# A graph layer's second filter matmul in two PSUM banks, its products and transposes one unit later

## The edit

The second layer writes to two PSUM banks in turn. After step 24 the product of a unit is made two steps behind the newest unit (one before), its transposes and weighing three (two before); at step 24 itself none is made. Targets and products have four places in SBUF. The bucket sums of all rounds but the last have one bank, so that a new sum opens only when the one before has been gathered; the second sum of a step comes behind the second layer, and its gather at the head of VectorE's next step. The transposes and the matmul of an h group share that one bank, the groups come every three steps (two before), and the windows reach new groups at half the pace. Round 0 is unrolled whole.

```diff
-PEEL_FIRST = 22
+PEEL_FIRST = 28
+SWITCH = 24
+H_EVERY = 3
...
-        hg = sb("hg", [LANES, 2, TILES_U, F])
+        hg = sb("hg", [LANES, RING, TILES_U, F])
...
-        p_w = ps("p_w", [F, TILES_U, LANES])
+        p_w = [ps(f"p_w{v}", [F, TILES_U, LANES]) for v in range(2)]
...
-        p_seg = [ps(f"p_seg{v}", [LANES, BANK]) for v in range(2)]
+        p_seg = ps("p_seg", [LANES, BANK])
+        p_sums = [p_seg, p_w[1][:, :, :].rearrange("p k n -> p (k n)")]
...
-            return 1 if p < H_ONE else min(n_h, H_AHEAD + max(0, p - H_LAND))
+            return 1 if p < H_ONE else min(n_h, H_AHEAD + max(0, p - H_LAND) // 2)
...
-            if st.i is not None or st.rnd > 0 or at < 0 or at % 2:
+            if st.i is not None or st.rnd > 0 or at < 0 or at % H_EVERY:
...
-                self.bank = (first_sum[rnd] + (j // 2 if pair else j)) % 2
+                self.last = rnd == rounds - 1
+                self.bank = j % 2 if self.last else 0
...
+            def behind(self, early):
+
+                if self.rnd == 0 and self.i is None and self.c <= SWITCH:
+                    return early if self.c < SWITCH else None
+                return early + 1
...
# ScalarE
-                wait_for(act, s_turn, n, 1, -1)
+                wait_for(act, s_turn, n, 1, 1 - RING)
...
-                if st.has(2):
-                    keys(st.at(2), st.ring(2), st.rnd_of(2))
-                    weigh(st.at(2), st.ring(2))
+                if back and st.has(back):
+                    keys(st.at(back), st.ring(back), st.rnd_of(back))
+                    weigh(st.at(back), st.ring(back))
                 if st.has(1):
-                    take_targets(st.at(1), st.v(1))
+                    take_targets(st.at(1), st.ring(1))
...
# VectorE
+                for it in st.items(2)[1:]:
+                    if it.closes:
+                        gather_sum(it)
...
-                if st.has(1):
-                    places(st.at(1), st.v(1), st.ring(1), st.i is None and st.rnd == 0 and st.c == mid_step + 1)
-                for it in st.items(1):
+                for it in st.items(1)[:1]:
                     if it.closes:
                         gather_sum(it)
                 if st.has(1):
+                    places(st.at(1), st.v(1), st.ring(1), st.i is None and st.rnd == 0 and st.c == mid_step + 1)
+                if st.has(1):
                     row_numbers(st.at(1), st.v(1), st.ring(1))
-                    product_of(st.at(1), st.v(1))
+                back = st.behind(1)
+                if back and st.has(back):
+                    product_of(st.at(back), st.v(back), st.ring(back))
...
# TensorE
-                wait_for(pe, s_prod, n)
-                pe.matmul(p_w[:, :, :].rearrange("f k e -> f (k e)"), w_f2[:, :], act1[:, v, :], start=True, stop=True).then_inc(s_w, 1)
+                wait_for(pe, s_prod, n, 1, -1)
+                pe.matmul(p_w[v][:, :, :].rearrange("f k e -> f (k e)"), w_f2[:, :], act1[:, v, :], start=True, stop=True).then_inc(s_w, 1)
...
-                if it.opens:
+                if it.last and it.bucket > 0:
                     wait_for(pe, s_agg, it.n, 1, -1)
+                elif it.opens:
+                    wait_for(pe, s_agg, it.n)
...
-                for it in st.items(1):
+                for it in st.items(1)[:1]:
                     bucket_sum(it)
-                if st.has(2):
-                    turn(st.at(2), st.v(2))
+                back = st.behind(2)
+                if back and st.has(back):
+                    turn(st.at(back), st.ring(back))
                 if st.has(1):
                     rank(st.at(1), st.ring(1), st.rnd_of(1), st.opens(1))
                     targets(st.at(1), st.pair(1), st.q(1), st.v(1))
                     filter2(st.at(1), st.v(1))
+                for it in st.items(1)[1:]:
+                    bucket_sum(it)
```

More of the change, by code:

```diff
@@ L232, in build @@
         hid = act1[:, :, 0:GROUP]
-        hid_lin = hg[:, :, :, :].rearrange("p b k f -> p b (k f)")[:, :, 0:GROUP]
+        hid_lin = hg[:, 0:2, :, :].rearrange("p b k f -> p b (k f)")[:, :, 0:GROUP]
         g_dst = sb("g_dst", [LANES, TILES_U], I32)
@@ L238, in build @@
         p_z = ps("p_z", [LANES, BANK])
-        p_w = ps("p_w", [F, TILES_U, LANES])
+        p_w = [ps(f"p_w{v}", [F, TILES_U, LANES]) for v in range(2)]
         p_h = ps("p_h", [F, TILES_U, LANES])
         p_m = ps("p_m", [LANES, TILES_U, F])
-        p_u = [p_w, p_h]
+        p_u = [p_w[0], p_h]
         p_pos = ps("p_pos", [LANES, BANK])
@@ L317, in h_bank @@
         def h_bank(g):
-            return p_seg[1][:, :].rearrange("p (k n) -> p k n", k=H_TILES)
+            return p_seg[:, :].rearrange("p (k n) -> p k n", k=H_TILES)
         def peel(rnd):
@@ L324, in h_ready @@
         def h_ready(p):
-            return 1 if p < H_ONE else min(n_h, H_AHEAD + max(0, p - H_LAND))
+            return 1 if p < H_ONE else min(n_h, H_AHEAD + max(0, p - H_LAND) // 2)
         def h_at(st, lag):
             at = st.c - H_FROM - lag
-            if st.i is not None or st.rnd > 0 or at < 0 or at % 2:
+            if st.i is not None or st.rnd > 0 or at < 0 or at % H_EVERY:
                 return None
-            g = H_AHEAD + at // 2
+            g = H_AHEAD + at // H_EVERY
             return g if g < n_h else None
@@ L572, in _ @@
                       allow_small_or_imprecise_dtypes=True)
-            pool.iota(win_limit[:, :], pattern=[[H_GROUP, n_pairs]], base=H_GROUP * (H_AHEAD - H_LAND) - WINDOW, channel_multiplier=0,
+            pool.iota(win_limit[:, :], pattern=[[H_GROUP // 2, n_pairs]], base=H_GROUP * H_AHEAD - H_GROUP // 2 * (H_LAND + 1) - WINDOW, channel_multiplier=0,
                       allow_small_or_imprecise_dtypes=True)
@@ L676, in transposed @@
                     act.wait_ge(s_hm, g - 1)
-                act.copy(hT[:, g % 2, :, :], p_seg[0][:, :].rearrange("p (k n) -> p k n", k=H_TILES)).then_inc(s_hTs, 1)
+                act.copy(hT[:, g % 2, :, :], p_seg[:, :].rearrange("p (k n) -> p k n", k=H_TILES)).then_inc(s_hTs, 1)
             def first_part(g):
@@ L768, in step @@
                     transposed(h_at(st, 2))
+                if h_at(st, 3) is not None:
+                    first_part(h_at(st, 3))
                 if h_at(st, 4) is not None:
-                    first_part(h_at(st, 4))
-                if h_at(st, 5) is not None:
-                    second_part(h_at(st, 5))
+                    second_part(h_at(st, 4))
                 if h_at(st, H_STORE) is not None:
@@ L787, in step @@
                     fill(2, st.c if st.i is None else st.i * BODY + st.c)
-                if st.chunk(2):
-                    act.wait_ge(s_prep, PREPS * (st.chunk(2) + 1))
-                    if st.chunk(2) == 1:
+                back = st.behind(2)
+                if back and st.chunk(back):
+                    act.wait_ge(s_prep, PREPS * (st.chunk(back) + 1))
+                    if st.chunk(back) == 1:
                         act.wait_ge(s_weights, 16)
-                if st.has(2):
-                    keys(st.at(2), st.ring(2), st.rnd_of(2))
-                    weigh(st.at(2), st.ring(2))
+                if back and st.has(back):
+                    keys(st.at(back), st.ring(back), st.rnd_of(back))
+                    weigh(st.at(back), st.ring(back))
                 if st.has(1):
-                    take_targets(st.at(1), st.v(1))
+                    take_targets(st.at(1), st.ring(1))
                 if st.has(0):
@@ L1007, in units_of, with product_of @@
                 dve.tensor_tensor(unit_hot[:, slot, :], pair_hot[:, 0, :], pair_hot[:, 1, :], ALU.add).then_inc(s_units, 1)
-            def product_of(n, v):
+            def product_of(n, v, slot):
                 wait_for(dve, s_hg, n, 1, 1)
                 wait_for(dve, s_w, n, 1, 1)
-                dve.scalar_tensor_tensor(hg[:, v, :, :], p_w[:, :, :], bias_w[:, :], hg[:, v, :, :], ALU.add, ALU.mult
+                dve.scalar_tensor_tensor(hg[:, slot, :, :], p_w[v][:, :, :], bias_w[:, :], hg[:, slot, :, :], ALU.add, ALU.mult
                                          ).then_inc(s_prod, 1)
@@ L1054, in gather_sum @@
                 rows = agg[:, bass.ds(first, it.wide), :]
-                new = p_seg[it.bank][:, 0:it.wide * NODE_P].rearrange("p (l n) -> p l n", n=NODE_P)
+                new = p_sums[it.bank][:, 0:it.wide * NODE_P].rearrange("p (l n) -> p l n", n=NODE_P)
                 if it.rnd == 0:
@@ L1076, in step @@
                     row_numbers(st.at(1), st.v(1), st.ring(1))
-                    product_of(st.at(1), st.v(1))
+                    product_of(st.at(1), st.v(1), st.ring(1))
                     smu(st.at(), st.v())
@@ L1118, in step @@
                     node_shift(H_AHEAD, n_h, H_AHEAD + 1)
[L1119 to L1122, removed]
+                if h_at(st, 5) is not None:
+                    third_part(h_at(st, 5))
+                if h_at(st, 3) is not None:
+                    rest_of_h(h_at(st, 3))
```

(30 more changed lines are left out.)

## The program it belongs to

```python
h = relu(layernorm(x)) @ W_in2f.T                        # 12500 nodes x 128
Wij = smu(f_ij @ W_f1.T + b_f1) @ W_f2.T + b_f2          # 400000 edges x 128, f_ij has 20 columns
Wij = Wij * rcut_ij[:, None]
x_ij = h[idx_j] * Wij                                    # idx_j = dst, sorted
agg = segment_sum(x_ij, idx_i, num_segments=12500)       # idx_i = src, in random order
out = x + smu(agg @ W_o1.T + b_o1) @ W_o2.T + b_o2
```

## The kernel as it stood

| | before |
| --- | --- |
| median of 3 runs | 4149.47 us (4145.04 to 4151.69) |
| profiled execution, its own time | 4144.69 us |
| profiled span | 4142.9 us |
| busy: PE / DVE / ACT / POOL | 3497.9 / 3780.7 / 2190.7 / 3048.8 us |
| share of the span: PE / DVE / ACT / POOL | 84% / 91% / 53% / 74% |

### One profiled run, no edit

One profiled execution on the slowest core, in us unless ns is written; L12 is line 12 of the kernel. 1 busy time (PEld: TensorE's weight loads), 2 busy tenths in 40 slices (PEclk: granted clock), 3 DMA queues, 4 the chain that ended last, 5 costly groups with the idle time before them and its releaser, 6 DMA issues.

```text
span 4142.9 us, 90216 instructions
## 1 busy us (share of the span) xinstructions
PE 3497.9 (84%) x19070; PEld 2321.5 (56%) x19070; DVE 3780.7 (91%) x13416; ACT 2190.7 (53%) x7302; POOL 3048.8 (74%) x3173
## 2 busy tenths in 40 slices
PE   6677668888888888888888899988889989998989
PEld 3344335555555555555555566655556666666658
DVE  8889779998899898999988999999999989999997
ACT  5577555555555555555555555555555545554543
POOL 5777777777777777777777777777777767777772
PEclk9999999999999999999999999999999999999999
DMA  8677656677665565665655666666656676676657
GB/s 210 161 176 187 168 145 187 185 190 188 187 168 160 161 162 162 163 161 163 164 160 159 174 194 188 186 190 167 167 167 183 198 174 190 190 210 181 192 165 233
DMA packets 467312, 736.89 MB, mean 178 GB/s; under 512 B 87264, under 2 KB 265802, under 8 KB 466880
## 3 DMA queue, kind: packets, MB, share of 16 engines
q1 hardware_dynamic: 299382, 461.45, 46.1%
q0 software_dynamic: 100000, 206.60, 14.5%
q10 hardware_dynamic: 67626, 65.48, 4.8%
HBM read 465.36 MB, written 267.82 MB: 177 GB/s over the span
## 4 chain that ended last, share of the span: by engine, by line
POOL 26%; DVE 22%; issue 20%; DMA 15%; PE 13%; ACT 2%; ACTq 1%; POOLq 1%; DVEq 0%; SPq 0%
POOL sorted_rows L598 26%; DMA sorted_rows<-msg,row_idx 14%; DVE product L1020 4%; DVE seg_hot L1046 3%; DVE hg L1012 3%; PE p_w L1228 3%; DVE act L989 3%; DVE onehot L998 3%; PE p_seg L1273 3%; PE p_h L1243 2%; PE p_m L1234 2%; PE p_z L1223 2%; DVE pair_hot L1004 1%; DVE pick L993 1%; ACT msg L733 1%
## 5 line engine op out<-in xcount | busy, mean ns | idle before, releaser
L598 POOL DMA_INDIRECT sorted_rows<-msg,row_idx x3125 | 3007.5, 962 | 1016.7 <-issue 904.7
L733 ACT ACTIVATE msg<-p_m,weight 128x128 f32<-128x128 f32 x3136 | 893.4, 368 | 1156.4 <-PE p_m L1234 1151.4
L1273 PEld LDWEIGHTS p_seg<-seg_hot,seg 128*128 128x128 f32 x8288 | 1030.3, 192 | 324.3 <-issue 323.6
L1273 PE MATMUL p_seg<-seg_hot,seg 128*128 128x112 f32 x8288 | 1028.2, 274 | 13.9 <-issue 7.5
L1234 PE MATMUL p_m<-ident,hg 128*128 128x128 f32 x3136 | 516.1, 288 | 583.2 <-DVE hg L1012 579.6
L1020 DVE CUSTOM_DVE_ANT_0 product<-onehot,p_pos,start_at 128x112 bf16<-128x112 bf16 x3136 | 851.9, 327 | 10.8 <-PE p_pos L1262 4.3
L1228 PE MATMUL p_w<-act,w_f 128*128 128x512 f32 x1568 | 825.3, 609 | 4.2 <-DVE act L989 4.2
L1223 PE MATMUL p_z<-attr,w_f 128*128 128x512 f32 x1568 | 815.7, 602 | 7.9 <-DMA attr<-in_attrT 4.9
L1234 PEld LDWEIGHTS p_m<-ident,hg 128*128 128x128 f32 x3136 | 336.0, 142 | 807.8 <-DVE hg L1012 668.3
L717 ACT ACTIVATE gelu<-p_z 128x512 f32<-128x512 f32 x784 | 468.9, 598 | 442.7 <-PE p_z L1223 442.6
L1243 PE MATMUL p_h<-pick,win 128*128 128x512 bf16 x2352 | 653.6, 388 | 0.6 <-DMA win<-h 0.6
(11 more groups left out here) (116 smaller groups left out, 2232.1 us busy)
## 6 DMA issues: line engine op xcount, KB each, us to landing
seg<-sorted_rows SPq DMA_DIRECT2D x448, 322.5 KB
seg<-sorted_rows SPq DMA_DIRECT2D x196, 516.0 KB
ends<-ends SPq DMA_DIRECT2D x392, 256.0 KB
sorted_rows<-msg,row_idx POOLq DMA_INDIRECT x3125
sorted_rows<-zero_rows ACTq DMA_DIRECT2D x336, 129.0 KB
win<-h SPq DMA_DIRECT2D x392, 96.0 KB
attr<-in_attrT SPq DMA_DIRECT2D x392, 80.0 KB
seg<-sorted_rows SPq DMA_DIRECT2D x56, 387.0 KB
```

The costliest lines, as they stand in the source:

```text
L598: pool.indirect_dma_start(out=sorted_rows[:, :], out_offset=bass.IndirectOffsetOnAxis(ap=row_idx[:, slot, k:k + 1], axis=0), in_=msg[:, sl ...
L733: last = act.activation(msg[:, slot, k, 0:F], p_m[:, k, :], ACT.Copy, scale=weight[:, bass.ds(n.value(TILES_U, k), 1)])
L1273: last = pe.matmul(out, seg[:, it.slot, l * it.tiles + k, 0:F], seg_hot[:, it.slot, l * it.tiles + k, :], start=(k == 0), stop=(k == it.ti ...
```

## Measured

Slower: a run takes 1.2% more time than it did.

The kernel after takes 4200.05 us (median of 6 runs, 4192.65 to 4203.57), the kernel before beside it 4150.02 us (6 runs): the ratio is 1.0123, with a 95% interval of 1.011 to 1.0136. It is slower by 1.2%; the forecast was 4142 us, with 4161 us as the upper end of its range.

What follows compares the result with a forecast made beforehand. The prediction took GpSimd's scatter issue to bound the kernel. Of 22.4 us that GpSimd loses against its pace it counted on a third: 4149.5 - 7.5 = 4142 us, range 4117 to 4161 us.

Steps and rivals of the forecast that it cites:

- GpSimd bounds the kernel: Whole kernel: GpSimd issues 3,125 scatters one after the other, at its own pace of 1.266 us per instruction from 1600 to 2100 us.
- Taking the product off the second layer of its own step: VectorE's products use the bank filled one step earlier; the wait removed is small, 9.8 us of idle time ahead of 784 products.
- the later message: Unit n's message comes one step later, but its scatter already waits for unit n+2's second layer, so GpSimd's path stays unmoved there.
- The expected gain of 7.5 us: A third of GpSimd's 22.4 us loss, won by h groups spread over three steps and fewer waits for the second layer.
- 22.4 us that GpSimd lost against its pace: GpSimd's winnable loss: 6.0 us in the stage with the h groups, 8.8 and 7.6 us late in the run.
- the stage with the h groups: Stretch of 320 us in which GpSimd issues 248 instructions and loses 6.0 us against its pace of 1.266 us each.
- Work that the change leaves as it is: Late in the run VectorE is busy for 292.23 of 300 us with unchanged work, so only a third of 22.4 us counts.
- The way to the other side: One bank makes TensorE wait for gathers; first layer and VectorE slip behind two sums in a step: 4166 us, slower chance 0.18.
- the late losses: GpSimd's losses against its pace late in the run, 16.4 us; the forecast's slower case has them double.

## Looking back

### Why the prediction was wrong

**The main cause.** Two second-layer banks were paid for with one of the two bucket-sum banks, and that is where the time goes. Given only the bucket part of the change (one bank for the sums, a step's second sum behind the second layer, the gathers, which add a finished sum to `agg` and free its bank, ahead of VectorE's look-up of places), the kernel before took 4200.55 us, as long as with the whole change (4200.05 us). The cost falls into parts, each measured by a run against the kernel before, the microseconds reckoned from the ratio:

| what was changed in the kernel before | ratio (95% interval) | cost |
| --- | --- | --- |
| gathers ahead of the places | 1.0027 (1.0017 to 1.0037) | 11 us |
| a step's second sum behind the second layer | 1.0018 (1.0009 to 1.0026) | 7.5 us |
| both of these | 1.0045 (1.003 to 1.0059) | 19 us |
| both, and one bank in all rounds but the fourth and the last | 1.0059 (1.0043 to 1.0076) | 24 us |
| both, and one bank in all rounds but the last | 1.0126 (1.0109 to 1.0142) | 52 us |
| the whole change | 1.0123 (1.011 to 1.0136) | 51 us |

So the one bank's wait costs 34 us on top of the new order (1.26% less 0.45%; no run has it in the old order), and 28 of them (1.26% less 0.59%) come from the fourth round's sums, where 112 sums fall on 80 steps. A sum that opens the bank must wait until VectorE has gathered the one before. Where a step has two sums, either its second can wait for the gather of its first in the same step, or the first sum of the next step can wait for a gather that VectorE makes only at the head of its own next step; after the change 6.6 us of the 29.9 us of waits in that stretch are of the first kind and 23.3 us of the second. TensorE stands, and behind the sum stand the first layer or the second layer of the step; the second layer that releases a scatter comes late, and GpSimd runs dry: with one bank it waited 36.2 us for it in that stretch of 420 us, with two 6.5 us.

**GpSimd bounds the kernel: right where it was read, too wide elsewhere.** From 1600 to 2100 us it issued 395 instructions before and after, at the same pace, while VectorE's busy time grew by 7 us: slack took it up. But from 2345 to 2765 us GpSimd stood at its pace too (331 instructions at 1.266 us are 419 of 420 us), with VectorE busy for 405.57 us and TensorE for 383.63 us. There was little slack behind the same face, and the prediction took no row of that stage. Busy time alone would not have told the cost, though: from 3150 to 4000 us the two were as busy before the change (VectorE 96%, TensorE 92% of the time; 97% and 91% from 2345 to 2765 us), and there one bank cost nothing that shows. What differed was the single wait: 1.32 us on average (34.3 us in 26 waits) in the one stretch, 0.42 us (46.5 us in 110) in the other.

**Taking the product off the second layer of its own step: right as mechanism, worth nothing that shows.** VectorE's idle time ahead of the products went from 19.4 to 0.9 us. The whole change and its bucket part alone are equal within their intervals, so the two second-layer banks, the later products and messages and the slower h groups together bring and cost nothing beside the one bank. No loss from the later message shows, as said.

**The expected gain of 7.5 us: wrong.** It was a third of 22.4 us that GpSimd lost against its pace. In the stage with the h groups GpSimd issued 248 instructions before and after. Late, from 3300 to 4000 us, it issued 14 fewer.

**"Work that the change leaves as it is" on VectorE: wrong.** The instructions are the same 13,416, but their busy time rose from 3780.7 to 3824.5 us. A gather behind the places ran in the gap in which the row numbers wait for the last place; moved ahead of the places, it adds about 0.2 us to the step (1.53 to 1.74 us from `unit_hot` to the product). With that move alone the kernel took 0.27% longer.

**The way to the other side: the right mechanism, mis-sized, and given too small a chance.** This is the step that failed. The prediction named the wait for gathers with one bank and the slip in steps with two sums, but its sum had no term for them. As a rival it priced them at 16.4 us, by doubling the late losses, which made 4166 us, above the upper end of its own range (4161 us); to slower it gave a chance of 0.18. The wait cost 34 us and the new order 19 us. That price came from a stretch after 3300 us. The steps with two sums stand mostly before it, and there the wait alone cost 28 us; late, 46.5 us of the same wait cost nothing that shows, since GpSimd issued as much as with two banks (645 and 646 instructions).

That the free columns of the one bank did not help is a matter of how the kernel guards it: a pair of sums fills 224 of 512 columns, yet the next one waits for the whole bank. The Trainium skill's page "PSUM — Partial Sum Buffer", under "PSUM bank collisions raise a hardware error", says to guard by bank and quadrant rather than by address, since two engines at the same bank and quadrant (32 partitions) at one time raise an error. No run here shows that.

### What to carry to other kernels

When a change buys a second buffer for one stage with a buffer of another, price the loss in the stage where the losing buffer is used most densely, here where two sums fall in one step, not from the average or from where waits are longest now. An engine at its own pace says nothing of how much slack the others have behind it: read their busy time in each stretch, and how long a single wait is there. An independent instruction that stands between a producer and the instruction that waits for it may cost little there (0.10 us here for a gather of 0.38 us), and more one place earlier (0.27 us).

### What the runs showed that was not expected

- The place of one VectorE instruction was worth 11 us of 4150. In steps without other waits the time from `unit_hot` to the product has a median of 1.48 us without a gather, 1.58 us with one behind the places and 1.75 us with one ahead of them (1200 to 1700 us, in the kernel before and in the run with this move alone; 11 steps without and 48 and 49 with a gather).
- A wait may be long in sum and free: 46.5 us of TensorE's waits for gathers from 3150 to 4000 us changed GpSimd's count by one instruction in 646, while 34.3 us of it from 2345 to 2765 us cost 20.
- Effects of changes of place add up here within their intervals: 0.27% and 0.18% apart, 0.45% together.
